# The low part of the first normalised rows, computed by VectorE instead of POOL

**Profile.** The page is one execution under the profiler, slowest core; times in us unless marked ns, Lnnn a source line. Parts: engine busy times, 40 slices in busy tenths (PEclk is TensorE's granted clock), DMA queues, the critical chain, the costliest instruction groups (busy, mean ns, idle before and its releaser), DMA issues.

```text
span 296.7 us, 9232 instructions
## 1 busy us (share of the span) xinstructions
PE 268.9 (91%) x3750; PEld 199.7 (67%) x3750; DVE 242.0 (82%) x480; ACT 220.5 (74%) x378; POOL 142.8 (48%) x155
## 2 busy tenths in 40 slices
PE   8996869594996999999999999999999999977996
PEld 8975657373475875787478757885688568634755
DVE  2879878979899689997999789978997699769483
ACT  5544687977778489976998699859995999395290
POOL 2884866794756275747565665244422311132100
PEclk9999988897798999999999999999999999998999
DMA  7646997876696759895959697739473754263502
GB/s 259 135 72 139 240 249 164 145 128 126 118 139 105 144 85 211 132 203 77 194 147 149 144 183 139 146 71 164 127 134 68 124 130 82 48 107 108 110 35 71
DMA packets 52810, 39.69 MB, mean 134 GB/s; under 512 B 31520, under 2 KB 44192, under 8 KB 52512
## 3 DMA queue, kind: packets, MB, share of 16 engines
q0 software_dynamic: 10944, 15.73, 34.9%
q1 hardware_dynamic: 40960, 22.44, 31.7%
q10 hardware_dynamic: 864, 0.93, 0.9%
HBM read 16.28 MB, written 4.19 MB: 69 GB/s over the span
## 4 chain that ended last, share of the span: by engine, by line
PE 37%; DVE 27%; issue 12%; ACT 11%; DMA 6%; POOL 5%; SPq 1%; ACTq 0%; POOLq 0%; DVEq 0%
PE ps L1010 36%; DVE row_max L502 5%; POOL hid L322 4%; DVE shifted L506 3%; ACT k_x L848 3%; DVE prob_t L512 3%; DMA hid<-in_table,idx_sb 3%; DMA hid<-in_rows 3%; DVE w L609 3%; DVE w L613 2%; ACT L877 2%; DVE hid L461 2%; ACT act L877 2%; DVE stats L467 2%; DVE n L442 1%
## 5 line engine op out<-in xcount | busy, mean ns | idle before, releaser
L1010 PE MATMUL ps<-t,w 128*128 128x256 bf16 x512 | 62.8, 281 | 2.2 <-DVE w L613 2.1
L848 ACT ACTIVATE k_x<-ps,cols_sb,k_down 128x256 f32<-128x256 f32 x124 | 59.8, 570 | 2.3 <-PE ps L1010 2.3
L1010 PE MATMUL ps<-n_t,t 128*128 128x512 f16 x256 | 60.4, 386 | 0.1
L322 POOL DMA_INDIRECT hid<-in_table,idx_sb x32 | 52.8, 1651 | 15.2 <-issue 8.2
L1010 PEld LDWEIGHTS ps<-t,w 128*128 128x128 f16 x512 | 51.0, 101 | 11.1 <-DVE w L613 3.0
L877 ACT ACTIVATE act<-ps,cols_sb 128x512 f32<-128x512 f32 x64 | 40.7, 704 | 8.5 <-PE ps L1010 8.4
L613 DVE TENSOR_TENSOR w<-act,w 128x512 f16<-128x512 f32 x64 | 42.8, 681 | 2.5 <-ACT w L885 1.5
L1010 PEld LDWEIGHTS ps<-n_t,t 128*128 128x128 bf16 x256 | 24.6, 99 | 27.9 <-issue 2.3
L338 POOL TENSOR_SCALAR var<-mom 128x2 f32<-128x2 f32 x16 | 4.7, 292 | 79.9 <-DVE mom L473 79.9
L1010 PE MATMUL ps<-n_t,w_hi 128*128 128x256 f16 x256 | 38.5, 273 | 0.3 <-DVE n_t L449 0.3
L1010 PE MATMUL ps<-v_x,prob_t 128*32 128x68 f32 x1024 | 19.7, 229 | 16.6 <-DVE prob_t L512 14.0
(11 more groups left out here) (93 smaller groups left out, 491.8 us busy)
## 6 DMA issues: line engine op xcount, KB each, us to landing
v_x<-v_sb SPq DMA_DIRECT2D x64, 68.0 KB
hid<-in_rows SPq DMA_DIRECT2D x16, 256.0 KB, 4.8
hid<-bo_all POOLq DMA_DIRECT2D x16, 256.0 KB, 6.3
hid<-in_rows POOLq DMA_DIRECT2D x16, 256.0 KB, 4.3
hid<-y POOLq DMA_DIRECT2D x12, 256.0 KB, 6.4
out<-hid SPq DMA_DIRECT2D x12, 256.0 KB, 3.1
w<-in_w SPq DMA_DIRECT2D x2, 1024.0 KB, 7.5
n_t<-n_parts SPq DMA_TRANSPOSE x52, 2.7
```

Of the source, the lines that this page charges most:

```text
L322: nc.gpsimd.indirect_dma_start(hid[:, tile(c, t)], None, table, bass.IndirectOffsetOnAxis(ap=idx_sb[:, c * T + t:c * T + t + 1], axis=0), ...
L848: last = nc.scalar.activation(k_x[:, c % 2, g, h, :], ps[:, BANK_K, g * CT:(g + 1) * CT], ACT.Identity, bias=cols_sb[:, col:col + 1], scal ...
L1010: return nc.tensor.matmul(o, l, r, start=start, stop=stop)
```

**Old kernel.**

| what | value |
|---|---|
| median time | 297.96 us |
| the profiled execution's own time, and its span | 298.64 us, 296.7 us |
| TensorE busy (matmuls) | 268.9 us, 91% |
| DVE busy | 242.0 us, 82% |
| ScalarE (ACT) busy | 220.5 us, 74% |
| POOL busy | 142.8 us, 48% |
| POOL's low part, line 359, 10 times | 1.14 us each (median) |
| mean granted TensorE clock | 0.965 of full speed |

**Task.**

```python
def _layernorm(x, axis=-1, eps=1e-05):
    m = jnp.mean(x, axis=axis, keepdims=True)
    v = jnp.var(x, axis=axis, keepdims=True)
    return (x - m) / jnp.sqrt(v + eps)
...
h = _L0_tok_ref(x, L0_tok_W, L0_tok_b)                      # rows of W, plus b
h = h + _L0_attn_ref(_layernorm(h, axis=-1), ...)           # q, k, v, softmax(q k / 4) v, output projection
h = h + _L0_ffn_ref(_layernorm(h, axis=-1), ...)            # 256 -> 1024, gelu, 1024 -> 256, ternary weights
return h
```

**Modification.** Ten calls (chunks 6 to 15) are removed from POOL's list and put into DVE's, near the end of step s. DVE's function was already there. Between the new call and the next step's `softmax_top` there is at most `aggregate1(s + 4)`, which even steps and step 3 have there.

```diff
@@ POOL
-            def low_part1(c):
-                pool.wait_ge(n1hi_ready, c - BY_PE + 1)
-                nc.gpsimd.tensor_tensor(n1_parts[:, c % 2, :, 1, :], n1[:], n1_parts[:, c % 2, :, 0, :], ALU.subtract)\
-                    .then_inc(n1lo_ready, 1)
-
...
                 deviation2(s)
-                if live(s + 3):
-                    low_part1(s + 3)
                 if live(s + 4):
                     deviation1(s + 4)
@@ DVE
                 if m is not None and s < NC - 1:
                     parts(m, 2)
+                if live(s + 3):
+                    low_part1(s + 3)
                 if live(s + 4) and (s == 3 or n is not None):
                     aggregate1(s + 4)
```

**Outcome.** Change in run time: +1.4%.

The changed kernel takes 302.61 us (median of 6 runs, 301.6 to 303.98) beside 298.16 us (6 runs, 297.42 to 300.85) of the kernel before. The ratio is 1.0135, with a 95% interval of 1.0081 to 1.019: 4.0 us more, between 2.4 and 5.7 us. The profiled execution took 303.93 us, with a span of 302.1 us.

A forecast was written before the change was run, and what follows sets the result against it. VectorE, nearly always busy in steps 3 to 12, was taken to bound the kernel at odd steps' ends: five boundaries at 0.61 us make 3.05 us, 297.96 + 3.05 is 301.0 us, taken as 301.1 us, between 299.9 and 302.3 us.

The forecast's parts named there:

- The mechanism: Steps 3 to 12: a subtraction moved to VectorE costs 0.61 us at ends of odd steps, nothing at ends of even steps.
- The cost of one: Each of ten moved 128x512 subtractions, steps 3 to 12: adds about 0.61 us to VectorE.
- The slack of even steps: Ends of even steps: VectorE idles 1.13 us until TensorE has the scores, so 0.61 us fits in free.
- What left POOL: POOL, steps 3 to 12: ten times 1.14 us leave, on no chain since POOL mostly waits for VectorE; worth nothing.
- The rival that didn't happen: Even steps: TensorE's own queue sets them, only step 3 pays, 298.6 us; within 1% had chance 0.41.
- The sum: Ends of steps 3, 5, 7, 9 and 11: five boundaries at 0.61 us, 3.05 us in all.
- The added risk: Ahead of even steps' contexts: TensorE idles 0.6 us more; a lower clock could add up to 1 us.

**Why the prediction was right, and what it left out.**

**The mechanism.** The change moves ten subtractions, one at the end of each of steps 3 to 12, from POOL to VectorE (DVE in the rows); a step runs from one row maximum of the softmax on VectorE to the next. The prediction was that a subtraction on VectorE costs only where the next row maximum starts right behind VectorE's work, at the ends of odd steps, and is free at the ends of even steps, where VectorE waits for TensorE's scores. That is shown. The main cause of the measured outcome is VectorE's added time at the ends of the odd steps: from one row maximum to the next, odd steps grew by 0.62, 0.61, 0.58 and 0.54 us (steps 5, 7, 9, 11) and step 3 by 0.84 us, even steps by nothing (at most 0.01 us). With only the five subtractions of odd steps on VectorE the kernel was 4.9 us slower (3.6 to 6.2), with only those of even steps 0.3 us (-0.7 to 1.4).

**The cost of one.** Forecast 0.61 us each, from the distance between the starts of a like instruction and its follower (0.61 us, for a listed 0.69 us). In the changed kernel the moved subtraction starts at 153.31 us and the row maximum at 153.92 us, 0.61 us.

**The slack of even steps.** Forecast: 1.13 us of idle time takes 0.6 us. It fell to 0.54 us. With three subtractions in each even step the idle time was gone, and steps 6, 8 and 10 grew by 0.58 to 0.60 us, close to the 1.77 us of work less 1.13 us (0.64 us). So idle time that waits for TensorE ahead of the row maximum was real slack, and hardly more than that.

**What left POOL.** Forecast to be worth nothing. With POOL's ten subtractions kept, and the same ten done on VectorE besides, the kernel was still 4.6 us slower (2.8 to 6.5), of which up to 1 us is its own: at the end of step 3 POOL's subtraction held VectorE's up. Its steps 5, 7, 9 and 11 grew by 0.51 to 0.61 us, as in the changed kernel. POOL's 1.14 us each bought no time by going.

**The rival that didn't happen.** The other side was that TensorE's own queue sets the even steps, so that only step 3 pays. It doesn't hold: the four subtractions of steps 5, 7, 9 and 11 alone made the kernel 3.0 us slower (1.8 to 4.2). In step 8 TensorE's stretch behind the turned probabilities was 9.27 us after, 9.26 us before, only later.

**The sum.** Forecast 3.05 us; steps 3 to 12 of the profiled executions are 3.17 us longer, of which step 3 has 0.84 us. There the subtraction accounts for 0.60 us (88.80 us to the 89.40 us at which its follower starts); the other 0.24 us is a longer wait of VectorE for ScalarE ahead of another low part (0.69 us after, 0.45 us before). The measured 4.0 us (2.4 to 5.7) holds the sum. On the 297.96 us that the forecast started from, the ratio gives 302.0 us, inside 299.9 to 302.3 us; the median of the changed kernel's own runs, 302.61 us, is just above. The 301.1 us were about 1 us low, and that the time lies in the range owes something to the width of the range, since the sum accounts for 3.2 of the 4.0 us only.

**What stays open.** That 1 us, and why the kernel with the five subtractions of odd steps alone measured 4.9 us where its steps 5 to 11 and one subtraction in step 3 explain about 3 us. Its parts measured apart give 0.3 us (step 3) and 3.0 us (the other four). The excess is no single case: four kernels measured 4.0, 4.9, 3.6 and 3.0 us more, where their steps 3 to 12 explain 3.2, 3.0, 2.7 and 2.3 us (changed kernel, odd steps alone, three subtractions in even steps, steps 5 to 11 alone). Only the second of these sums lies outside its interval. Much of the scatter lies ahead of the change: step 3's row maximum came at 67.1 us in the profile before and at 67.3 to 69.3 us in the seven others, with the same instructions up to there. Between 30 and 38 us the granted clock was 1.00 in the profile before and 0.79 after. The mean clock goes along with the slowest kernel: its four runs, with the five subtractions of odd steps alone, had a mean granted clock of 0.959 to 0.965, thirteen of the kernel before beside them an average of 0.977. Whether the change has a hand in that, or it was chance, isn't shown; no trace has an instruction of the change ahead of those places.

**The added risk.** The prediction named one: TensorE idles 0.6 us more ahead of the contexts (its products of probabilities and values) of even steps, and a lower clock could cost up to 1 us. The longer idle time came, as in step 8 before and after:

```profile
156.00 1.16 PE L1010 MATMUL ps<-v_x,prob_t 128*32 128x68 f32 x64 [0.42 <-DVE prob_t L512]
```

```profile
160.04 1.18 PE L1005 MATMUL ps<-v_x,prob_t 128*32 128x68 f32 x64 [1.02 <-DVE prob_t L505]
```

From the row maximum of step 5 to that of step 12 it cost nothing: the granted clock was 1.00 in both kernels, and even steps kept their length. In step 4, where the idle time went from 2.50 to 3.10 us, it stays open. The two profiled executions are alike there (granted clock 0.90, 17.04 and 17.03 us). But among all eight traces step 4 ran at 0.90 in all four kernels with the longer idle time, and in only two of the four with 2.5 us; in the other two it ran at 1.00 and was 1.1 to 1.7 us shorter. If the change makes the lower clock more frequent in step 4, that is part of the missing 1 us; the kernel with step 3 alone changed, 0.3 us slower (-0.7 to 1.4), neither shows it nor rules it out.

**What to carry to other kernels.**

An instruction moved to a busy engine costs its start-to-start distance at each boundary where the next critical instruction follows without a gap, and nothing where that engine waits for another for longer than this. So count the boundaries of each kind in the timeline, instead of adding up busy time: here ten instructions of about 0.67 us added 6.1 us of busy time, 3.2 us to the steps and 4.0 us to the measured time. Freeing an engine that mostly waits for the one that gets the work bought nothing here.

**What the runs showed of the hardware that was not expected.**

**VectorE and POOL hold each other up.** With both subtracting 128x512 from SBUF at once, VectorE's took 1.65 us instead of 0.67 us: it ended at 89.68 us, 0.56 us behind POOL's end, as if it had waited for that. POOL's took 1.51 us instead of 1.14 us, and did so in the kernel before as well, behind a VectorE subtraction already under way:

```profile
85.96 0.69 DVE L613 TENSOR_TENSOR w<-act,w 128x512 f16<-128x512 f32 x1
86.16 1.51 POOL L359 TENSOR_TENSOR n_parts<-n,n_parts 128x512 f16<-128x512 f32 x1
```

The small instruction of POOL ahead of it (L342, 128x2) took 1.14 to 1.15 us at the ends of odd steps, beside that same VectorE instruction, and 0.72 us at the ends of even steps. The Trainium skill, GPSIMD Engine Reference, in section 1, Specifications, says that POOL shares its SBUF interfaces with VectorE, with contention for VectorE instructions that have two SBUF inputs; these rows agree. At the other boundaries POOL's subtraction ran beside VectorE's row maximum over PSUM, and took 1.14 to 1.15 us.

**The lower TensorE clock comes in some executions only.** Behind the same idle time of 3.89 us the same 64 matmuls took 1.16 us (granted clock 1.00) or 2.04 us (0.50). Step 4, with the same work for TensorE in both, lasted 15.39 us with only the subtractions of even steps moved (1.00) and 17.04 us before (0.90). That is 1.65 us, beside the 4.0 us that the whole change costs, so step lengths late in the kernel are the better measure of a small change.
